# Two attention blocks: the next unit's layer norm inside the closing norm, query roundings on ScalarE, subtractions between row maxima, results stored by group

## The edit

In `a1` and `a2`, the layer norm of the unit after the next is computed inside the closing norm of a unit: its moments stand between the closing norm's moments and its use of the reciprocal deviations, its normalization at the end. It has rooms of its own (`h_mean`, `h_var`, `h_rstd`). The first one of a block stands ahead of the block's loop. All roundings to bf16 of queries and keys go to ScalarE, and all subtractions to VectorE, singly after chunks 5, 7, 9 and 11; GpSimd keeps the key subtractions of a block's first unit only. The projections move from chunks 4 and 7 to chunks 2 and 5. The projection's bias is added to `beta` once. The 16 output stores start by fours, each after its unit of `f3`. Some semaphores are merged (`a1`, `a2`, `a3` loads share one).

```diff
-        def row_maxima(dve, k, m, b, link, between=None):
-            chunk_maxima(dve, k, m, b, range(CHUNKS // 2))
-            if between is not None:
-                between()
-            chunk_maxima(dve, k, m, b, range(CHUNKS // 2, CHUNKS))
+        def row_maxima(dve, k, m, b, link, split_for=None):
+            for c in range(CHUNKS):
+                chunk_maxima(dve, k, m, b, (c,))
+                if split_for is not None:
+                    if c in (5, 9):
+                        rest_of_queries(dve, k, split_for, (c - 5) // 4)
+                    if c in (7, 11):
+                        rest_of_keys(dve, k, split_for, (c - 7) // 4)
             maxima_parts(dve, m, b, link)
...
+        def round_queries(act, k, g, part):
+            if part == 0:
+                act.wait_ge(mh["q"], mh_unit(k, g) + 1)
+            else:
+                act.wait_ge(mh["q_left"], split_no(k, g) * (PARTS - 1) + part)
+            m = act.activation(mh_parts[:, 0, part, :], mh_room[:, 0, :], ACT.Copy)
+            m.then_inc(mh["q_round"] if part < PARTS - 1 else mh["q_parts"], 1)
+
+        def rest_of_queries(dve, k, g, part):
+            dve.wait_ge(mh["q_round"], split_no(k, g) * (PARTS - 1) + part + 1)
+            left = mh_room[:, 0, :]
+            dve.tensor_tensor(left, left, mh_parts[:, 0, part, :], ALU.subtract).then_inc(mh["q_left"], 1)
+
+        def rest_of_keys(dve, k, g, part):
+            dve.wait_ge(mh["k_round"], mh_unit(k, g) * PARTS + part + 1)
+            left = mh_room[:, 1, :]
+            dve.tensor_tensor(left, left, mh_parts[:, 1, part, :], ALU.subtract).then_inc(mh["k_left"], 1)
...
             for c in range(8):
-                if c in (4, 7) and not last:
-                    if c == 7:
+                if c in (2, 5) and not last:
+                    if c == 5:
                         pe.wait_ge(s["q"], m0 + 2)
-                    qk_tensor(pe, k, g + 1, int(c == 7), 5)
+                    qk_tensor(pe, k, g + 1, int(c == 5), 5)
                 row_chunk(pe, k, m0, 1, c)
...
                     act.activation(mh_p[:, 4 * (n % 2) + j, 0:width], bank[:, j, 0:width], ACT.Exp).then_inc(s["p"], 1)
+                    if n == 2 and j == 1 and not last:
+                        round_queries(act, k, g + 1, 2)
+                        round_keys(act, k, g + 1, 2)
...
-                        qk_scalar(act, k, g + 1, (5, 5))
-                        for part in range(PARTS):
-                            round_keys(act, k, g + 1, part)
+                        qk_scalar(act, k, g + 1, (5, 5), (0,))
+                        round_queries(act, k, g + 1, 0)
+                        qk_scalar(act, k, g + 1, (5, 5), (1,))
+                        round_keys(act, k, g + 1, 0)
+                        round_queries(act, k, g + 1, 1)
+                        round_keys(act, k, g + 1, 1)
...
-            if k == "a1":
-                link(dve.tensor_copy(y[:, :, :], normed[:, :, :]))
-            head_vector(dve, unit_no(k, g) + 1, following(g), link)
-            row_maxima(dve, k, m0, 1, link, None if last else lambda: split_queries(dve, k, g + 1, link))
+            row_maxima(dve, k, m0, 1, link, None if last else g + 1)
...
-                link(dve.tensor_tensor(y[:, :, :], y[:, :, :],
-                                       w["a1_rows"][:, None, 3 * D:4 * D].to_broadcast([P, TILES, D]), ALU.add))
...
-            tail_vector(dve, k, g, link)
-            link.close(0 if not last else 2 * SPLIT)
+            moments(dve, lambda n: y[:, n, :], LN_EPS, link, var_ready)
+            if not last:
+                head_moments(dve, (g + 2) % GROUPS, link)
+            normalize(dve, k, g, norms_per[k] - 1, y, link)
+            rows = stream[:, bass.ds(g * TILES, TILES), :]
+            link(dve.tensor_tensor(rows, rows, y[:, :, :], ALU.add))
+            if not last:
+                if k == "a1":
+                    link(dve.tensor_copy(y[:, :, :], normed[:, :, :]))
+                head_normalize(dve, unit_no(k, g) + 2, (g + 2) % GROUPS)
+            link.close(0 if not last else LAST_MISSING[k])
...
             scan_queue(sp, load)
-            sp.wait_ge(steps["f3"], GROUPS * STEPS["f3"])
             for c in range(NCH):
+                if c % TILES == 0:
+                    sp.wait_ge(steps["f3"], (c // TILES + 1) * STEPS["f3"])
                 sp.dma_start(out_rows[c], stream[:, c, :]).then_inc(stored, 16)
...
-            head_pool(pool, unit_no(k, g) + 1)
-            if k in ("a1", "a2") and not last:
-                mh_pool(pool, k, g + 1)
+            if k not in ("a1", "a2"):
+                head_pool(pool, unit_no(k, g) + 1)
...
             norm_pool(pool, k, g, norms_per[k] - 1)
+            if k in ("a1", "a2") and not last:
+                head_pool(pool, unit_no(k, g) + 2)
```

More of the change, by code:

```diff
@@ L70, with __init__ @@
 class Steps:
-    def __init__(self, engine, sem, g, per):
-        self.engine, self.sem, self.g, self.per, self.n = engine, sem, g, per, 0
+    def __init__(self, engine, sem, g, per, base=0):
+        self.engine, self.sem, self.g, self.per, self.base, self.n = engine, sem, g, per, base, 0
     def __call__(self, instruction):
@@ L79, in __call__ @@
         self.n += 1
-        self.engine.wait_ge(self.sem, self.g * self.per + self.n)
+        self.engine.wait_ge(self.sem, self.g * self.per + self.base + self.n)
     def close(self, missing=0):
@@ L95 @@
     "f0": HEAD + 1 + TOP2 + 5 + 1 + NORM + 2 + TAIL,
-    "a1": 1 + HEAD + SPLIT + NORM + 2 + PAIR * SPLIT + TILES + 1 + TAIL,
+    "a1": 1 + HEAD + NORM + 2 + PAIR * SPLIT + TILES + TAIL,
     "f1": HEAD + 3 + TOP2 + 11 + TAIL,
-    "a2": HEAD + SPLIT + PAIR * SPLIT + TILES + TAIL,
+    "a2": HEAD + PAIR * SPLIT + TILES + TAIL,
     "f2": HEAD + 1 + 3 + TOP2 + 2 + TAIL,
@@ L102 @@
 }
+LAST_MISSING = {"a1": SPLIT + HEAD + 1, "a2": SPLIT + HEAD}
 def build(nc, t, out):
@@ L146, in build @@
         rstd = sb("rstd", [P, TILES])
+        h_mean = sb("h_mean", [P, TILES, 1])
+        h_var = sb("h_var", [P, TILES])
+        h_rstd = sb("h_rstd", [P, TILES])
         minus_half = sb("minus_half", [P, TILES])
@@ L188, in build @@
         a1_dy = at("a1_dy", [P, BW])
-        loaded = {k: sem(f"loaded_{k}") for k in ("x", "const", "a0", "f0", "a1", "f1", "a2", "f2", "a3", "f3")}
+        loaded = {k: sem(f"loaded_{k}") for k in ("x", "const", "a0", "f0", "a1", "f1", "f2", "f3")}
         setup = sem("setup")
@@ L207, in build @@
         first_steps = sem("first_steps")
-        first_max = sem("first_max")
         first_qk = sem("first_qk")
@@ L230, in following, with moments @@
             return (g + 1) % GROUPS
-        def moments(dve, rows, eps, link, done):
+        def moments(dve, rows, eps, link, done, mean=mean, var_eps=var_eps):
             for i in range(TILES):
@@ L250, in head_moments @@
         def head_moments(dve, g, link):
-            moments(dve, lambda i: stream_tile(g, i), LN_EPS, link, head_var)
+            moments(dve, lambda i: stream_tile(g, i), LN_EPS, link, head_var, h_mean, h_var)
         def head_normalize(dve, u, g, to=normed):
@@ L256, in head_normalize @@
             for i in range(TILES):
-                dve.tensor_scalar(to[:, i, :], stream_tile(g, i), mean[:, i, :], rstd[:, i:i + 1],
+                dve.tensor_scalar(to[:, i, :], stream_tile(g, i), h_mean[:, i, :], h_rstd[:, i:i + 1],
                                   ALU.subtract, ALU.mult).then_inc(normed_ready, 1)
@@ L265, in head_pool @@
             pool.wait_ge(head_var, u + 1)
-            pool.tensor_tensor(rstd[:, :], var_eps[:, :], minus_half[:, :], ALU.pow).then_inc(head_rstd, 1)
+            pool.tensor_tensor(h_rstd[:, :], h_var[:, :], minus_half[:, :], ALU.pow).then_inc(head_rstd, 1)
         def head_tensor(pe, u, b, of=normed):
@@ L281, in norm_of, with normalize @@
             moments(dve, lambda n: source[:, n, :], eps, link, var_ready)
+            normalize(dve, k, g, i, source, link)
+        def normalize(dve, k, g, i, source, link):
             dve.wait_ge(rstd_ready, norm_no(k, g, i))
@@ L414, in build @@
         MH_SEMS = ("q_psum", "q", "q_parts", "k_psum", "k", "k_round", "k_left", "v_psum", "v", "written", "stacked0", "stacked1",
-                   "s_psum", "max", "max3", "maxt_psum", "max_parts", "max_rows", "st_psum",
+                   "q_round", "q_left", "s_psum", "max", "max3", "maxt_psum", "max_parts", "max_rows", "st_psum",
                    "p", "ot_psum", "ot", "otb_psum", "on", "ont_psum", "ont", "proj", "proj_read")
@@ L431, in qk_tensor, with qk_scalar @@
               .then_inc(mh["k_psum" if c else "q_psum"], 1)
-        def qk_scalar(act, k, g, banks):
+        def qk_scalar(act, k, g, banks, which=(0, 1)):
             s, masked, m0 = mh, k == "a2", mh_unit(k, g)
-            for c, (name, scale) in enumerate((("q", float(HD) ** -0.5), ("k", 1.0))):
+            for c in which:
+                name, scale = (("q", float(HD) ** -0.5), ("k", 1.0))[c]
```

(28 more changed lines are left out.)

## What the kernel has to compute

```python
x = x + _layernorm(_L0_attn_ref(_layernorm(x), ...))   # a0
x = x + _layernorm(_L0_ffn_ref(_layernorm(x), ...))    # f0
x = x + _layernorm(_L1_attn_ref(_layernorm(x), ...))   # a1: 16 heads, bias, out + layernorm(x)*gamma + beta
x = x + _layernorm(_L1_ffn_ref(_layernorm(x), ...))    # f1
x = x + _layernorm(_L2_attn_ref(_layernorm(x), ...))   # a2: 16 heads, ALiBi, causal
x = x + _layernorm(_L2_ffn_ref(_layernorm(x), ...))    # f2
x = x + _layernorm(_L3_attn_ref(_layernorm(x), ...))   # a3: a scan
x = x + _layernorm(_L3_ffn_ref(_layernorm(x), ...))    # f3
return x                                               # (8, 256, 128) float32
# inside a1 and a2, per head of width 8:
attn = softmax(q @ k.T * scale + bias);  out = attn @ v
```

## Where the time went without the edit

| | before |
|---|---|
| time, median of 3 | 2311.3 us |
| profiled execution: its own time, its span | 2318.77 us, 2317.0 us |
| busy PE, VectorE (DVE), ScalarE (ACT), GpSimd (POOL) | 2008.8, 1445.2, 888.1, 205.5 us |
| last unit-closing ScalarE step (L656) of `a1` and `a2` | first of the eight starts at 415.1 us, last at 977.8 us |
| a unit of `a1` or `a2` in steady state | about 61 to 65 us |
| windows 415 to 475 us (`a1`): PE, DVE, ACT, POOL busy | 47.19, 36.42, 23.87, 5.45 us of 60 |
| windows 816 to 877 us (`a2`): PE, DVE, ACT, POOL busy | 47.81, 32.84, 23.22, 4.59 us of 61 |

### Its profile

The page is one execution under the profiler, slowest core; times in us unless marked ns, Lnnn a source line. Parts: engine busy times, 40 slices in busy tenths (PEclk is TensorE's granted clock), DMA queues, the critical chain, the costliest instruction groups (busy, mean ns, idle before and its releaser), DMA issues.

```text
span 2317.0 us, 41643 instructions
## 1 busy us (share of the span) xinstructions
PE 2008.8 (87%) x15732; PEld 1264.5 (55%) x15732; DVE 1445.2 (62%) x3753; ACT 888.1 (38%) x1508; POOL 205.5 (9%) x215
## 2 busy tenths in 40 slices
PE   4899896778877777899998549999999999989996
PEld 3576674545554555577776324444444444347775
DVE  5645446666567555423235739999999999943332
ACT  2444323333432333344433544444444444233331
POOL 1400001000001000000001410101001010000000
PEclk8899997778988887899999755555555555579998
DMA  5000021212202222200001452122121222200000
GB/s 176 1 1 0 0 60 40 59 40 42 84 0 60 61 52 47 49 1 0 0 0 44 132 103 43 40 46 45 41 48 40 46 45 41 105 1 1 0 0 18
DMA packets 172384, 93.33 MB, mean 40 GB/s; under 512 B 89312, under 2 KB 166032, under 8 KB 171408
## 3 DMA queue, kind: packets, MB, share of 16 engines
q1 hardware_dynamic: 171432, 91.08, 16.1%
q10 hardware_dynamic: 816, 0.39, 0.1%
HBM read 68.09 MB, written 22.96 MB: 39 GB/s over the span
## 4 chain that ended last, share of the span: by engine, by line
PE 43%; issue 33%; DVE 16%; DMA 3%; POOL 2%; SPq 2%; ACT 1%; POOLq 0%; DVEq 0%; ACTq 0%
PE bank L828 10%; PE bank L811 9%; PE bank L1248 6%; PE bank L1218 5%; DVE arena L1528 4%; PE bank L1234 4%; DVE arena L1521 3%; DVE arena L502 2%; PE bank L472 1%; DMA arena<-k_scr 1%; PE bank L1168 1%; DMA arena<-arena 1%; POOL rstd L266 1%; DVE y L284 1%; PE bank L1262 1%
## 5 line engine op out<-in xcount | busy, mean ns | idle before, releaser
L828 PEld LDWEIGHTS bank<-arena 128*128 128x128 f32 x3520 | 421.5, 197 | 57.6 <-issue 38.6
L828 PE MATMUL bank<-arena 128*128 128x128 f32 x3520 | 428.5, 281 | 16.4 <-DVE y L1046 13.1
L1354 ACT ACTIVATE arena<-bank 128x512 f32<-128x512 f32 x512 | 275.4, 596 | 372.7 <-PE bank L1218 372.3
L811 PE MATMUL bank<-normed_t,arena 128*128 128x512 f32 x896 | 411.9, 608 | 7.2 <-DVE arena L975 4.4
L1521 DVE TENSOR_TENSOR arena<-arena 128x512 f32<-128x512 f32 x512 | 327.9, 680 | 37.8 <-ACT arena L1354 27.9
L1043 DVE SCALAR_TENSOR_TENSOR y<-bank,gates,y 128x128 f32<-128x128 f32 x480 | 135.1, 344 | 333.4 <-PE bank L828 331.5
L1528 DVE TENSOR_TENSOR arena<-bank,arena 128x512 f32<-128x512 f32 x512 | 328.0, 681 | 18.5 <-PE bank L1234 16.3
L1218 PEld LDWEIGHTS bank<-arena 18*128 18x128 bf16 x4096 | 201.1, 116 | 228.7 <-ACT arena L1354 150.1
L1218 PE MATMUL bank<-arena 18*128 18x64 bf16 x4096 | 264.7, 281 | 43.1 <-DMA arena<-dtp_scr 42.2
L1248 PE MATMUL bank<-arena 128*32 128x256 f32 x2048 | 276.7, 634 | 0.8 <-DVE arena L1528 0.8
L811 PEld LDWEIGHTS bank<-normed_t,arena 128*128 128x128 f32 x896 | 167.6, 195 | 189.0 <-issue 176.2
(11 more groups left out here) (275 smaller groups left out, 1964.6 us busy)
## 6 DMA issues: line engine op xcount, KB each, us to landing
arena<-q_scr SPq DMA_DIRECT2D x48, 192.0 KB
arena<-k_scr SPq DMA_DIRECT2D x48, 192.0 KB
arena<-dtp_scr SPq DMA_DIRECT2D x192, 48.0 KB
arena<-up_scr SPq DMA_DIRECT2D x128, 72.0 KB
arena<-bp_scr SPq DMA_DIRECT2D x128, 36.0 KB
arena<-in_f_up SPq DMA_DIRECT2D x2, 2048.0 KB
arena<-in_f_down SPq DMA_DIRECT2D x2, 2048.0 KB
q_scr<-arena SPq DMA_DIRECT2D x8, 384.0 KB, 2.6
```

What stands on the lines that cost most here:

```text
L811: pe.matmul(bank[:, u % 4, :], up[:, u * P:(u + 1) * P], normed_t[:, :], start=True, stop=True)\
L828: m = pe.matmul(bank[:, 4 + i % 2, t_ * D:(t_ + 1) * D], hidden(k, i, f, slice(t_ * P, (t_ + 1) * P)), down[:, (h0 + f) * D:(h0 + f + 1) * ...
L1354: act.activation(to, bank[:, fill_bank(f), :].rearrange("p (d x u) -> p x d u", d=8, u=2), ACT.Exp).then_inc(ss["decay"], 1)
```

## A guess before measuring

In the attention blocks TensorE is busiest, but its waits on VectorE and transfers stand in series and delay the whole unit. Savings of 17 + 7 + 7.5 = 31.5 us gave 2280 us, range 2267 to 2295.

## Measured

The edit saved 1.4% of the run time.

| | before | after |
|---|---|---|
| time, median (lowest to highest) | 2311.35 us (2310.96 to 2322.48) | 2281.7 us (2275.64 to 2287.12) |
| ratio to before, 95% interval | 1 | 0.9858 (0.9829 to 0.9888) |
| profiled execution: its own time, its span | 2318.77, 2317.0 us | 2287.12, 2285.3 us |
| busy PE, VectorE, ScalarE, GpSimd | 2008.8, 1445.2, 888.1, 205.5 us | 1997.3, 1430.2, 897.7, 190.5 us |

The changed kernel is 1.4% faster, by 29.7 us between the medians. Its runs lie 11.5 us apart, and the profiled execution is the longest of them; the one profiled before the change was also 7.4 us above its median (2318.77 against 2311.35). So one trace does not stand for the median. The difference of two ratios with intervals of about ±0.003 each is known to some ±9 us (an estimate from these intervals), so smaller effects are not settled by times here.

What follows compares the result with a forecast made beforehand.

Steps and rivals of the forecast that it cites:

- the split: After chunk 7, single subtractions replace VectorE's 4.31 us gap, saving about 2.9 us in each of six units, 17 us.
- the norm: In a1, TensorE's 2.34 us wait for the next unit's normed rows should vanish in three units, 7 us.
- the stores: At the kernel's end, twelve of sixteen output stores go earlier, saving three quarters of about 10 us, 7.5 us.
- The waits for max rows: In a2, 10.7 us in two units; some of the gain may be lost to them, but they should only shift.
- The way to a slower kernel: ScalarE's roundings and VectorE wait on each other: 4 us net in each of six units, 24 us, time about 2321 us.

## Review

### Why the prediction was right, and which of its terms was off

The forecast was 2280 us from three terms, 17 us for the split of queries and keys, 7 for the norm, 7.5 for the stores; measured were 2281.7 us, 29.7 us less than before. The main cause of the gain is the split: VectorE no longer stops TensorE in the middle of a unit. With the old splitting alone put back the kernel took 2301.8 us, 20 us more (17 us by the ratios to the kernel before, known to some ±9). That the sum of 31.5 us comes so close is in part luck: one term was too large as it was counted, the gains of two overlap, and in the profiled executions `a1` (its first chunk to its last closing copy) gained 20.8 us (275.6 to 254.8) where the forecast had 15.7, `a2` only 2.6 (244.3 to 241.6) where it had 8.7.

- **The split, forecast 17 us: right as a whole, borne out in the traces for `a1` alone.** Before, VectorE did five steps on the next unit's queries after chunk 7 while TensorE had only two banks for chunks; in `a1` the maxima stopped for 4.31 us and TensorE for 3.47. Now single subtractions of 0.68 us stand there, with the 0.7 assumed from a maximum over as many columns. Parts of it were tried singly. The projections' earlier place gained nothing that can be measured (with them late again 2283.3 us). The single placement is seen in the trace: with the four subtractions in one block TensorE stopped for 2.34 us. The median was then 2292.6 us, but the runs scatter too widely to price it (2277.8 to 2298.1), and the two blocks together took only 1.5 us longer than in the changed kernel's trace. With the old splitting put back, `a1` took 262.6 us, 7.8 to 10.8 more than in three executions without it (251.8 to 254.8), where the forecast had 8.7; `a2` took 241.2, within what the changed code itself takes (232.6 to 241.6), so that its share is not settled. The rest, VectorE having less to do there, three roundings gone to ScalarE and no GpSimd beside it, was not tried by itself.
- **The norm, forecast 7 us: its wait too large, its price open.** This is the term that was mis-sized: a wait of TensorE for the next unit's normed rows, 2.34 us in one unit, was counted in full in three `a1` units. Before the change the three waits were 2.34, 2.17 and 1.69 us, 6.2 in all. With the norm alone put back at the unit's start they were 0.89, 0.86 and 0.70 us, 2.4 in all. The kernel then took 2284.9 us, 3.2 us more, and 1.2 by the ratios; with some ±9 us neither is told from zero or from 7. Two other things account for most of the difference in the first wait: a bias addition of 0.69 us, which the change also took out of VectorE's closing work and which stayed out in that run, and TensorE's wait for the max rows just ahead, 1.32 us in that run and 0.68 before, behind which TensorE came later to the transposes. The forecast put down to the norm's place what several parts shared. The bias addition (four `a1` units, at most 2.8 us) had no term in the forecast and was not tried by itself, and neither were the merged semaphores.
- **The gains in `a1` overlap.** A unit there took 68.1 us before; with everything but the norm 61.4 to 61.6, with everything but the split 62.7 to 63.5, with both 59.6 to 61.5 in the first trace (59.0 to 60.3 in three others). So with the norm left back the rest of the change, the bias addition included, takes 6.7 us off a unit (68.13 to 61.46 on average), while the split adds only about 2.5 to the norm and the rest (63.1 to 60.5 on average). What the waits alone do not show is the clock: before, from 430.0 to 438.6 us, right behind the wait for the norm, TensorE had half its clock, and two projections took 1.9 us each that take 1.1 at full clock.

Windows over most of the first eight chunks of an `a1` unit, before and then after (window, its length, busy PE, weight loads, VectorE, ScalarE, GpSimd, granted clock, DMA share, GB/s):

```profile
430.00:438.60 8.60, 7.88 (x26) 3.53 (x25) 5.28 (x9) 2.11 (x4) 0.00 (x0) 0.50 0.00 0
```

```profile
425.50:432.00 6.50, 4.81 (x32) 2.45 (x30) 5.57 (x10) 3.34 (x6) 0.00 (x0) 1.00 0.00 0
```

TensorE is busy for 7.88 us of the first and for 4.81 us of the second, at clocks of 0.50 and 1.00. In the changed kernel the lower clock came later in the same unit: 0.50 from 434.9 to 441.7 us. The Trainium skill, "TensorE: Matmul & The Clock Gate", section "What's actually happening", says that the clock is a gate with two states, half rate for an idle array and full rate for a busy one. The two levels agree with these rows, and before the change an idle stretch of 2.34 us stands ahead of the lower one; in the changed kernel no wait for VectorE over 0.35 us stands in the 4.9 us ahead of it, of which TensorE was busy for 3.24.

- **The stores, forecast 7.5 us: right.** From the last addition to the end there are 4.6 us instead of 12.4, and with the stores alone put back it is 12.4 again; the kernel then took 2288.9 us, 7.2 more (11.6 by the ratios, not clear of the noise by itself).
- **The waits for max rows "should only shift": right, but another wait grew.** These waits are for the parts of the row maxima that a DMA brings to the stacks. In `a2` they went from 10.7 to 8.1 us in two units. In the profiled execution of the changed kernel TensorE instead waited 9.5 us for the next unit's stacks (1.7 before), and the chunks behind that wait ran partly at half clock, 10.4 us instead of 8.5. The units were then no shorter than before. In another execution of the same attention code, with only the stores put back, they took 58.4 to 58.7 us instead of 61.1 and 63.0, with 9.9 us of waits for max rows and 0.7 for stacks in two units (791 to 908 us). So the 2.9 us that were forecast for an `a2` unit are there in some executions and given back in others.
- **The way to a slower kernel, ScalarE and VectorE waiting for each other, did not come:** in the changed kernel's trace VectorE waited for no rounding in any unit. With the projections put back to their later places it waited 0.28 us in an `a1` unit and 1.08 in an `a2` unit, and the time (2283.3 us) does not show it.

### What to carry to other kernels

Where TensorE runs only two buffers ahead of VectorE, a block of VectorE work between two consumers stops it by nearly the block's length (here 4.3 to 4.4 us of block, 3.5 and 4.1 us of stop; 2.7 us of block, 2.3 us of stop): hand part of it to an engine with room, here the roundings, and put what must stay one step at a time between the consumers. Whether the stop reaches the time is another question: the shorter one could not be found in the length of the blocks. Waits of one engine in series are not worth their sum when each is removed: undo the parts one by one before giving each its price. When runs of one program lie 0.5% apart, compare units of several executions before reading a cause out of one trace, and look how much a stretch with the same code differs between them: here 1322.4 to 1329.9 us behind `a2`.

### What the runs showed of the hardware

- **Half clock in different places for the same code.** Identical attention code ran a stretch of `a2` in 10.4 us at a mean clock of 0.73 in one execution and in 8.6 us at 1.00 in another. Before the change runs lay 11.5 us apart (2310.96 to 2322.48), and after it too. With 36 filler matmuls ahead of that stretch it took 8.5 us at 1.00; the kernel's time was unchanged at 2280.1 us.
- **VectorE beside GpSimd.** In an `a1` unit before (the row below: busy us, mean ns, idle us before), the two subtractions of 128x512 fp32 took 1534 ns each on average on VectorE while GpSimd subtracted keys (1.15 and 1.28 us); the same operation takes 680 ns now that GpSimd does not. With the old splitting put back the subtractions took 0.69 us and two of three roundings 1.26 us instead of 0.42, as in the `a2` units before; GpSimd's first step, begun 0.05 us after a VectorE subtraction, then took 1.65 us. The Trainium skill, "SBUF — State Buffer", section "SBUF: two separate sides", says that the two engines share a pair of ports which one holds for a whole instruction while the other is blocked; that one of VectorE's steps grows by 0.8 us beside a GpSimd step of 1.15 us agrees with it.

```profile
L459 DVE TENSOR_TENSOR arena<-arena 128x512 f32<-128x512 f32 x2 | 3.1, 1534 | 0.1
```
